# Pass 0 of a six-pass graph kernel: five weighted tiles in place of eight, builds every 11.5 steps, ranks one step later

## The edit

`WEIGHTED[0]` holds 5 of the 20 dense tiles in place of 8 (3 more tiles are gathered, so pass 0 has 264 steps in place of 246). Builds and bins start every 11.5 steps in place of 10.5. The stages of a tile's binning from the ranks on, and everything behind them, come one step later, the block stores too. The 13 weighted block pairs of a tile are spread over 15 steps in place of 13. All 20 tiles are still built, with the same arithmetic.

```diff
--- before.py
+++ after.py
@@ -1367,16 +1367,16 @@
 DENSE = [t for t in range(NT - 2) if t * 20 // (NT - 2) != (t + 1) * 20 // (NT - 2)]
 ND = len(DENSE)
 DENSE_PASSES = (1, 2, 3, 4)
-WEIGHTED = {0: DENSE[1:16:2], 5: DENSE[1::2]}
+WEIGHTED = {0: DENSE[1::4], 5: DENSE[1::2]}
 SPARSE = [[t for t in range(NT) if t not in (DENSE if k in DENSE_PASSES else WEIGHTED[k])] for k in range(PASSES)]
 GROUPS = [GT * len(SPARSE[k]) for k in range(PASSES)]
 GBASE = [sum(GROUPS[:k]) for k in range(PASSES + 1)]
 DSTEPS = GT * (len(SPARSE[1]) - 2)
 BINNED = [(0, t) for t in DENSE] + [(1 if j < 15 else 3, t) for j, t in enumerate(SPARSE[1])]
-BIN_AT = [2 + 21 * i // 2 for i in range(ND)] + [3 + 11 * (i % 15) for i in range(NT - ND)]
+BIN_AT = [2 + 23 * i // 2 for i in range(ND)] + [3 + 11 * (i % 15) for i in range(NT - ND)]
 BUILT = [(0, t) for t in DENSE] + [(5, t) for t in WEIGHTED[5]]
 PACE = GT * (NT - len(WEIGHTED[5])) // len(WEIGHTED[5]) - 1
-BUILD_AT = [2 + 21 * i // 2 for i in range(ND)] + [PACE * i for i in range(len(WEIGHTED[5]))]
+BUILD_AT = [2 + 23 * i // 2 for i in range(ND)] + [PACE * i for i in range(len(WEIGHTED[5]))]
 SUMMED = [(k, t) for k in (0, 5) for t in WEIGHTED[k]]
 NB = 13
 OXN = 8
@@ -1391,10 +1391,10 @@
 RBG = -(-NT // 3)
 BIN = 64
 BC = 26
-STOREB = 22
+STOREB = 23
 MCR = 140
 PACK_AT = [1 + 27 * i // 8 for i in range(len(SPARSE[5]))]
-LASTB = {0: 26, 5: 7 + PACE}
+LASTB = {0: 29, 5: 7 + PACE}
 OFFSETS = [dict(Z=1, T=2, L=3, F=4, R=5, M=6, S=7)] + [dict(O=-1, Z=1, T=2, H=3, L=4, F=5, R=6, M=7, S=8)] * 3 + \
     [dict(Z=1, T=2, L=3, F=4, GT=5, G=6, LG=7), dict(Z=1, T=2, L=3, F=4)]
 STEPS = [GROUPS[k] + 9 for k in range(PASSES)]
@@ -1902,11 +1902,11 @@
             return [pos for pos in range(NB) if pos * steps // NB == n]
 
         def one_hot_places(u, n):
-            return places(n - 10, 10) if BUILT[u][0] == 0 else places(n - 4, PACE)
+            return places(n - 11, 10) if BUILT[u][0] == 0 else places(n - 4, PACE)
 
         def weighted_places(u, n):
 
-            return places(n - 11) if BUILT[u][0] == 0 else places(n - 5, PACE)
+            return places(n - 12, 15) if BUILT[u][0] == 0 else places(n - 5, PACE)
 
         def weighted_bank(u, pos):
             return 4 + (2 * ((NB * u + pos) % 2) if BUILT[u][0] == 5 else 0)
@@ -1926,7 +1926,7 @@
 
         def bin_step(k, g):
 
-            return [(b, g - BIN_AT[b]) for b, (of, _) in enumerate(BINNED) if of == k and 0 <= g - BIN_AT[b] <= 10]
+            return [(b, g - BIN_AT[b]) for b, (of, _) in enumerate(BINNED) if of == k and 0 <= g - BIN_AT[b] <= 11]
 
         def compaction(c):
 
@@ -2327,10 +2327,10 @@
                         last.then_inc(s_dq, 1)
 
             def block_ranks(b, n):
-                if n == 1:
+                if n == 2:
                     pe.wait_ge(s_bd, 3 * b + 1)
                     mm(bank(7, NT), tri[:, :], BCNT, start=True, stop=True).then_inc(s_bp, 1)
-                if n == 8:
+                if n == 9:
                     pe.wait_ge(s_bd, 3 * b + 2)
                     for c in range(WT):
                         last = mm(bank(7, 5 * BC, 64), OHR[:, c, :], MVF[:, c, :, :],
@@ -2389,7 +2389,7 @@
 
             def block_build(u, n):
                 if BUILT[u][0] == 0:
-                    for pos in places(n - 11, 10):
+                    for pos in places(n - 12, 10):
                         count_blocks(u, pos)
                 if weighted(u) is not None:
                     for pos in weighted_places(u, n - 1):
@@ -2668,7 +2668,7 @@
                 fn(TM1[:, :], bank(3, D), ACT.Copy).then_inc(s_gatec, 1)
 
             def block_copies(u, n):
-                for pos in places(n - 12, 10) if BUILT[u][0] == 0 else ():
+                for pos in places(n - 13, 10) if BUILT[u][0] == 0 else ():
                     f = NB * u + pos
                     m = pair_at(u, pos)
                     w = len(bins_of(m)) * P
@@ -2780,7 +2780,7 @@
                         if name == "GT":
                             gate_copy(p)
                     for b, n in bin_step(k, g):
-                        if n == 10:
+                        if n == 11:
                             keep_bins(b)
                     for u, n in build_step(k, g):
                         block_one_hots(u, n)
@@ -2924,7 +2924,7 @@
                                            s1.unsqueeze(1).broadcast_to((P, NT, WT)), ALU.is_equal))
                     v.scalar_tensor_tensor(most, most, BIN + 0.5, own, ALU.add, ALU.mult)
                     v.tensor_reduce(BCNT, ohs, AX.X, ALU.add).then_inc(s_bd, 1)
-                if n == 3:
+                if n == 4:
                     dve.wait_ge(s_bp, 2 * b + 1)
                     V.link(v.tensor_tensor(BSUM, bank(7, NT), BCNT, ALU.add))
                     v.tensor_copy(OHB[:, 0:1, 0:1], bank(7, 1).unsqueeze(2))
@@ -2932,7 +2932,7 @@
                     flat = OHB.rearrange("p s k -> p (s k)")
                     V.link(v.tensor_tensor_scan(CUB.rearrange("p s k -> p (s k)"), flat, flat, 0.0, ALU.add, ALU.max))
                     V.link(v.tensor_tensor(cus, cus, ohs, ALU.mult))
-                if n == 4:
+                if n == 5:
                     V.link(v.tensor_reduce(rank, cus.rearrange("p s k -> p k s"), AX.X, ALU.add))
                     v.tensor_scalar(over, rank, BIN + 0.5, float(BIN * (NT - 1 - t)), ALU.is_gt, ALU.mult)
                     v.scalar_tensor_tensor(base, s1, float(BIN), rank, ALU.mult, ALU.add)
@@ -2946,14 +2946,14 @@
                     V.link(v.tensor_scalar(column, code, 7, None, ALU.arith_shift_right))
                     v.tensor_copy(COLB, column)
                     V.link(v.scalar_tensor_tensor(LAMB, lane, 1.0, valid, ALU.add, ALU.mult))
-                if n == 5:
+                if n == 6:
                     v.tensor_tensor(OHR, LANES1.unsqueeze(1).broadcast_to((P, WT, P)), LAMB.unsqueeze(2).broadcast_to((P, WT, P)), ALU.is_equal)
-                if n == 6:
+                if n == 7:
                     V.link(v.tensor_tensor(OHC, iotab[:, 0:BC].unsqueeze(1).broadcast_to((P, WT, BC)),
                                            COLB.unsqueeze(2).broadcast_to((P, WT, BC)), ALU.is_equal))
                     v.tensor_tensor(MVF, OHC.unsqueeze(2).broadcast_to((P, WT, 5, BC)),
                                     FLDB.rearrange("p f k -> p k f").unsqueeze(3).broadcast_to((P, WT, 5, BC)), ALU.mult).then_inc(s_bd, 1)
-                if n == 9:
+                if n == 10:
                     dve.wait_ge(s_bp, 2 * b + 2)
                     bins = BINS[b % 2]
                     if b >= 2:
```

## What the kernel has to compute

```python
def _L0_gnn_ref(x, edge_src, edge_dst, edge_w, w_self, w_neigh):
    x_self = x @ w_self.T
    msgs = edge_w[:, None] * x[edge_src]
    x_neigh = jax.ops.segment_sum(msgs, edge_dst, num_segments=N)
    x_neigh = x_neigh @ w_neigh.T
    out = x_self + x_neigh
    norm = jnp.sqrt(jnp.sum(out * out, axis=1, keepdims=True))
    return out / jnp.maximum(norm, EPS)

x = _layernorm(x + _L0_gnn_ref(x, src, dst, edge_weight, w_self, w_neigh))
x = _layernorm(x + _L1_gnn_ref(...))   # three layers, unweighted sums: passes 1 to 3
x = _layernorm(x + _L2_gnn_ref(...))   # unweighted sum and experts: pass 4
x = _layernorm(x + _L3_gnn_ref(...))   # weighted sum: pass 5
```

## Where the time went without the edit

| | |
|---|---|
| median of 3 runs | 6867.29 us (6862.74 to 6889.93) |
| the profiled execution: its own time | 6870.79 us |
| its span | 6869.1 us |
| PE busy | 5293.1 us, 77% |
| PE weight load | 4284.9 us, 62% |
| DVE busy | 3688.6 us, 54% |
| ACT busy | 1764.3 us, 26% |
| POOL busy | 3858.0 us, 56% |
| mean granted TensorE clock | 0.893 |

### Profiler output for the unedited kernel

How to read it: one execution, slowest core, us unless ns; L and a number is a source line. 1 busy time by engine, 2 the same in 40 slices (tenths; PEclk the granted TensorE clock), 3 DMA queues, 4 the chain that set the end, 5 groups by cost and what they waited for, 6 DMA issues and landing times.

```text
span 6869.1 us, 102951 instructions
## 1 busy us (share of the span) xinstructions
PE 5293.1 (77%) x36004; PEld 4284.9 (62%) x36004; DVE 3688.6 (54%) x11685; ACT 1764.3 (26%) x4865; POOL 3858.0 (56%) x3737
## 2 busy tenths in 40 slices
PE   5888876688886888868888688881299975788776
PEld 3666664477765777746666577761288853666665
DVE  5766674466664666547777311125177745344443
ACT  3776763111111111112222100000033322222221
POOL 5666666566666766646666566661400032666665
PEclk8999987899998999979999899996699987899998
DMA  5333334666667777776666666662499952333333
GB/s 140 119 121 122 127 124 146 184 190 194 195 191 230 218 221 222 232 226 179 176 180 178 215 184 184 183 176 65 160 323 319 319 186 80 95 97 97 96 97 85
DMA packets 702161, 1180.82 MB, mean 172 GB/s; under 512 B 131306, under 2 KB 510312, under 8 KB 698924
## 3 DMA queue, kind: packets, MB, share of 16 engines
q0 software_dynamic: 212192, 625.22, 31.4%
q1 hardware_dynamic: 489450, 548.94, 24.8%
HBM read 1010.58 MB, written 164.46 MB: 171 GB/s over the span
## 4 chain that ended last, share of the span: by engine, by line
PE 36%; issue 19%; DVE 12%; POOL 10%; another core or an unknown queue 10%; DMA 7%; ACT 5%; SPq 1%; DVEq 0%; ACTq 0%; POOLq 0%
PE PS L2324 11%; POOL ring L2229 9%; PE PS L2300 6%; PE PS L2303 3%; PE PS L2442 3%; DMA ring<-expert_inputs 3%; PE PS L2386 3%; PE PS L2346 2%; PE PS L2530 2%; PE PS L2427 2%; PE PS L2539 2%; DMA pick<-dense_blocks 1%; ACT HH L2716 1%; DVE ST L3128 1%
## 5 line engine op out<-in xcount | busy, mean ns | idle before, releaser
L2229 POOL DMA_INDIRECT ring<-planes,REC x2088 | 2193.8, 1051 | 1229.7 <-issue 574.7
L2324 PE MATMUL PS<-HH,pick 128*128 128x256 bf16 (+1 forms) x7836 | 1056.4, 282 | 189.2 <-issue 137.1
L2229 POOL DMA_INDIRECT ring<-in_x,REC x738 | 798.3, 1082 | 417.8 <-issue 199.3
L2324 PEld LDWEIGHTS PS<-HH,pick 128*128 128x128 bf16 x7836 | 778.4, 101 | 374.9 <-issue 188.6
L2892 DVE TENSOR_SCALAR pick<-ring,REC 128x128 bf16<-128x128 bf16 x2088 | 419.8, 266 | 1073.3 <-remote 746.9
L2303 PE MATMUL PS<-ring,pick 128*128 128x256 f32 x2880 | 850.9, 427 | 174.7 <-DMA ring<-table,REC 94.2
L2300 PE MATMUL PS<-ring,pick 128*128 128x256 bf16 (+1 forms) x6264 | 865.8, 282 | 94.8 <-DMA ring<-planes,REC 47.2
L2229 POOL DMA_INDIRECT ring<-table,REC x702 | 672.3, 958 | 454.1 <-issue 308.8
L2303 PEld LDWEIGHTS PS<-ring,pick 128*128 128x128 f32 x2880 | 572.1, 211 | 363.3 <-DMA ring<-table,REC 126.3
L2300 PEld LDWEIGHTS PS<-ring,pick 128*128 128x128 bf16 x6264 | 621.6, 101 | 232.5 <-issue 76.0
L2890 DVE TENSOR_SCALAR pick<-iota,REC 128x128 f32<-128x128 f32 x1440 | 415.1, 357 | 577.3 <-remote 314.2
(11 more groups left out here) (350 smaller groups left out, 7818.0 us busy)
## 6 DMA issues: line engine op xcount, KB each, us to landing
HH<-in_L_gnn_w SPq DMA_DIRECT2D x280, 512.0 KB, 5.1
pick<-dense_blocks SPq DMA_DIRECT2D x480, 160.0 KB
ring<-dense_blocks SPq DMA_DIRECT2D x240, 160.0 KB
HH<-planes SPq DMA_DIRECT2D x64, 576.0 KB
ring<-planes,REC POOLq DMA_INDIRECT x2088
dense_blocks<-HH SPq DMA_DIRECT2D x20, 1568.0 KB
planes<-pick SPq DMA_DIRECT2D x147, 192.0 KB
expert_inputs<-VEC SPq DMA_DIRECT2D x41, 512.0 KB
```

What stands on the lines that cost most here:

```text
L2229: pool.indirect_dma_start(SLOTB[:, slot, 0:RP] if dense else SLOT[:, slot, 0:D], None, planes[k] if dense else tables[k], bass.IndirectOff ...
L2324: last = mm(bank(5 + n % 2, w), block, plane(m, t, w), start=t == 0 and m == 0, stop=t == NT - 1 and m == 2, skip_group_check=True)
```

## Forecast, written ahead of the run

The prediction took pass 0's step rate as what changes, with PE setting the pace in weighted stretches; 80 - 33 - 15 - 14 - 5 = +13 us gave 6880 us, range 6820 to 6930.

## Timing with the edit

The kernel now needs 0.58% more time.

The changed kernel takes 6919.1 us (median of 10, 6905.58 to 6928.06) against 6878.9 us (10 runs) for the kernel before. The ratio is 1.0058, with a 95% interval of 1.0046 to 1.0071, so the change costs 40 us (32 to 49). The profiled execution took 6912.5 us with a span of 6910.9 us.

The account below looks back on a forecast made before the run.

Parts of the forecast that it names:

- the three named outcomes: Whole kernel against before: faster by over 0.5% (chance 0.31), within 0.5% (0.37), slower by over 0.5% (0.32).
- The price of the trade: Pass 0: three more sparse tiles, 18 steps at 4.5 us, +80 us; three fewer weighted at 11 us each, -33 us.
- as foretold: Pass 0: PE's busy sum falls by 40 us or more, as a sparse tile's products take 11 us, a weighted tile's 24.
- Spreading the weighted pairs over 15 steps: Pass 0: the other five weighted tiles, over 15 steps in place of 13, may give back 15 us more.
- ranks a step later: Pass 0: removes PE's wait for the counts, up to 27 us for twenty tiles; half counted, 14 us.
- the wait that the prediction named: Pass 0: PE's wait for the counts, 12.2 us in 9 waits, so up to 27 us for twenty tiles.
- The wider spacing: Pass 0: the wider spacing was counted as a gain of 5 us.
- The strongest way to a faster kernel: Pass 0: all 264 steps at 4.45 us, pass 1175 us in place of about 1215, kernel 6827 us.
- the backlog of the eight: Pass 0: eight weighted tiles' backlog held back the steps between them, now also at 5.0 us.
- the granted clock was low in the steps without weighted work: Near the end of pass 0, no tile weighted: 4.5 us a step at clock 0.80 against 0.90 to 0.93.

## Looking back

### Why the prediction held within its range but fell short in size

The forecast was 6880 us, with a sum of +13 us and a range of 6820 to 6930 us; the kernel took 6919 us, +40 us. Of the 39 us between the two times 12 are the kernel before, which stood at 6867 us after three runs and at 6879 us after ten; 27 are the change. The likeliest of the three named outcomes was a change within 0.5% (0.37); the measured +0.58% is "slower by over 0.5%" (0.32), though its interval begins at 0.46%.

The main cause is the trade itself. With five weighted tiles in place of eight as the only edit, the kernel became 0.75% (0.58 to 0.92%) slower, about 52 us; the whole change costs 0.58% (0.46 to 0.71%), 40 us. Three weighted tiles became 18 gathered steps (a step is three gathers of 128 rows with their products). With the whole change, the mean step of pass 0 fell from 1209 us / 246 = 4.91 us to 1262 us / 264 = 4.78 us. At that mean the 18 steps cost 86 us, and the other 246, shorter by 0.134 us each, gave back 33 us, which makes the 53 us by which the last product of the pass came later; 11 us of them were made up again behind the pass.

- *The price of the trade was right in sum.* The prediction took 4.5 us a step for 18 steps, +80 us, and 11 us for each weighted tile taken away, -33 us: +47 us for the trade. The run that made the trade alone measured +52 us (40 to 63), and 48 us by the medians. No run measured the two halves apart, and that they fit so closely has some luck in it: in the profile of that run the 75 steps with weighted work took 5.17 us, as long as before (5.14 us), the 108 between them 4.7 us and the last 40, behind the last build, 4.2 us, where the prediction had 5.0 and 4.5 us. What carried this step was reading the rate of the steps in a stretch with weighted work and in one without, and not the sum of instruction times. On PE's busy time the trade looks like a gain: with the trade alone 901 us in place of 932 us in pass 0, and with the whole change 892 us, 40 us less, as foretold. But with the whole change PE idled 93 us more: 105 us more before the blocks and 51 us more before gathered products, 43 us less before the ranks.
- *Spreading the weighted pairs over 15 steps, -15 us, and ranks a step later, -14 us, failed.* The later ranks alone, with eight weighted tiles, made the kernel 0.12% (0.02 to 0.22%) slower, 8 us. They did remove the wait that the prediction named, and it was larger than the 27 us that it was put at: PE's idle time before the ranks went from 44.0 to 6.9 us over the pass. But idle time before the blocks, which come after them in PE's fixed order and need ScalarE's and VectorE's one-hots, rose from 116.5 to 168.0 us, and the steps with weighted work grew from 5.14 to 5.48 us. The spreading alone was not run; in the profiles the steps with weighted work took 5.48 us also with later ranks and spreading together at the old spacing, so nothing shows that spreading made them shorter. On top of the trade, at the old spacing, later ranks and spreading together brought +58 us where the trade alone had +52 us. The prediction counted 29 us for them. So this term was off by 35 us; the trade was off by 5 us the same way and the spacing by 13 us the other, which makes the 27 us between the sum, +13 us, and the measured 40 us. Each of these differences carries an uncertainty of 10 us or more.
- *The wider spacing was taken too small, -5 us.* With the old spacing put back, the changed kernel was at +58 us in place of +40 us, so it is worth about 18 us, with intervals of the two ratios that overlap (1.0051 to 1.0117 and 1.0046 to 1.0071). One execution of 6974.9 us at a clock of 0.798 raises the first of them; by the medians without it, the gain is 12 us.
- *The strongest way to a faster kernel, all 264 steps at 4.45 us, did not come true.* Its reason, that the backlog of the eight held back the steps between weighted tiles, was right in part: those steps fell from 4.92 to 4.63 us, but the steps with weighted work stayed at 5.2 us. Between 400 and 800 us they ran at 4.7 us, and where the builds run out, between 1150 and 1250 us, at 4.2 us. What is left of a step without weighted work seems to be shared by two limits. GpSimd spends 1.07 us on a gather and 0.27 us between two (849.8 and 217.3 us over 792), 4.0 us for the three of a step. With the 54 gathers of three such tiles left out, and their 18 steps kept, the kernel was 30 us faster than the changed one by the ratios, 28 by the medians, so about 30 of the 86 us hang on the gathers (GpSimd's work or their transfers, which the run does not tell apart); in the profiles these 18 steps took 4.0 us each in place of 4.7. TensorE's order looks like the other limit: with the count blocks a step further behind their one-hots its idle time before blocks fell by 97 us, but 49 us of that returned before gathered products, and the kernel gained 12 to 18 us, which the noise does not quite bear out (0.26 to 0.55% above the kernel before, against 0.46 to 0.71%).
- *That the granted clock was low in the steps without weighted work, 0.80 in a stretch of the kernel before, is no cause that a run could show.* With 894 further matmuls, six in each of 149 such steps, the mean clock over the kernel lay at 0.894 to 0.895, without them at 0.881 to 0.888, and over pass 0 at 0.88 in place of 0.84; the gathered products took 28 us less, the further matmuls 138 us, PE idled 64 us less, and the time stayed (0.63% above before, in place of 0.58%). A small gain and a small price may cancel in this.

GpSimd's share of the step fits what the Trainium skill says in "DMA: Bandwidth & Descriptors", section "SWDGE vs HWDGE vs iDMA": for DMAs issued from GpSimd a core of that engine computes the descriptors in software. The trace agrees, with 1.07 us of the engine for each gather of 128 rows. The Trainium skill's "Perfetto Trace Analysis", section "Identifying the Most-Contended Engine", says that the busy share of TensorE's matmuls is no good measure of how close a kernel is to its roofline, as pipelined instructions look smaller in a trace. No run here tests that reason; what this case shows is that 40 us less of this busy time went with a pass longer by 53 us.

What stays open: how much of GpSimd's waits before gathers that the profile gives no releaser for (22 us before, 67 us after) is the release of the gathers' buffers by the products, whether the gain of the wider spacing is real, and which engine's latency holds the steps with weighted work at 5.2 us. Neither eight weighted tiles at a spacing of 11.5 steps nor the spreading by itself was run.

### What to carry to other kernels

Where engines follow one fixed order by step, price a moved piece of work by the rate of the steps with it and without it, in stretches that differ in as little else as can be had, and not by its busy time. Before counting a removed wait as a gain, look at what the same engine waits for next: here an edit that took away waits of 37 us made the kernel 8 us slower, and one that took away 97 us at another place made it 12 us faster, within the noise. In this kernel 894 matmuls in TensorE's idle time cost nothing measurable, while 18 steps more of GpSimd's gathers (three gathers take it 4.0 us of a mean step of 4.8) cost 86 us: look which engine a moved piece of work falls to, and how much of each step that engine already fills.

### What was not expected of the hardware

Six further matmuls of 256 columns in each of 149 steps, 894 in all, cost no measurable time (1.0063, interval 1.0046 to 1.0080, beside 1.0058), though PE was busy with them for 138 us of the pass. Over the kernel the granted clock was 0.894 to 0.895 with them and 0.881 to 0.888 without; over the pass it was 0.88 and 0.84, and a gathered product took 435 ns in place of 454 ns on average. The higher clock brought no measurable gain either.
